# A depthwise convolution by 8x16-pixel patches on four column tiles, with the side columns loaded through GpSimd's queue

**Profiler page.** The page is one execution under the profiler, slowest core; times in us unless marked ns, Lnnn a source line. Parts: engine busy times, 40 slices in busy tenths (PEclk is TensorE's granted clock), DMA queues, the critical chain, the costliest instruction groups (busy, mean ns, idle before and its releaser), DMA issues. The chain is left out here.

```text
span 1402.0 us, 41556 instructions
## 1 busy us (share of the span) xinstructions
PE 1306.5 (93%) x14567; PEld 1136.4 (81%) x14567; DVE 1214.8 (87%) x2357; ACT 869.8 (62%) x1551; POOL 414.2 (30%) x375
## 2 busy tenths in 40 slices
PE   4999999999995999999999999999999989999998
PEld 3888888888875988999889998899988975666665
DVE  4877877877876999999999999999999967888887
ACT  3666666666654866668666686666866634454544
POOL 3444344444331111011111111101111005666666
PEclk8999999999998999999999999999999999999999
DMA  5466767677678878766777667876678343777774
GB/s 140 145 202 218 223 193 223 195 226 217 196 215 228 186 181 203 186 157 158 185 201 188 158 157 184 201 189 157 158 182 200 94 145 119 212 216 212 214 215 137
DMA packets 266239, 259.94 MB, mean 185 GB/s; under 512 B 13920, under 2 KB 227168, under 8 KB 260064
## 3 DMA queue, kind: packets, MB, share of 16 engines
q1 hardware_dynamic: 266208, 259.54, 67.3%
HBM read 158.82 MB, written 100.66 MB: 185 GB/s over the span
## 5 line engine op out<-in xcount | busy, mean ns | idle before, releaser
L730 PE MATMUL ps_dw<-raw_hi,hankel_hi 128*128 128x256 f32 x1152 | 348.1, 302 | 23.0 <-DVE raw_lo L895 9.6
L732 PE MATMUL ps_dw<-raw_hi,hankel_lo 128*128 128x256 f32 x1152 | 332.1, 288 | 0.0
L731 PE MATMUL ps_dw<-raw_lo,hankel_hi 128*128 128x256 f32 x1152 | 331.7, 288 | 0.0
L730 PEld LDWEIGHTS ps_dw<-raw_hi,hankel_hi 128*128 128x128 f32 x1152 | 220.7, 192 | 32.5 <-issue 32.3
L895 DVE TENSOR_TENSOR raw_lo<-raw_stage,raw_hi 128x256 fp32r<-128x256 f32 x384 | 233.9, 655 | 12.3 <-ACT raw_hi L833 7.4
L833 ACT CAST raw_hi<-raw_stage 128x512 fp32r<-128x512 f32 x192 | 228.1, 1189 | 9.6 <-DMA raw_stage<-raw_qkv 9.6
L731 PEld LDWEIGHTS ps_dw<-raw_lo,hankel_hi 128*128 128x128 f32 x1152 | 220.7, 192 | 0.0
L732 PEld LDWEIGHTS ps_dw<-raw_hi,hankel_lo 128*128 128x128 f32 x1152 | 220.3, 191 | 0.0
L1184 POOL TENSOR_TENSOR q_scaled_lo<-q_scaled,q_scaled_hi 128x512 fp32r<-128x512 f32 x128 | 161.1, 1280 | 130.3 <-ACT q_scaled_hi L1151 130.3
L891 DVE TENSOR_TENSOR hankel_lo<-hankel,hankel_hi 128x768 fp32r<-128x768 f32 x192 | 186.2, 970 | 8.3 <-ACT hankel_hi L828 8.2
L828 ACT CAST hankel_hi<-hankel 128x768 fp32r<-128x768 f32 x192 | 161.1, 840 | 4.4 <-DVE dw_v L965 3.4
(11 more groups left out here) (161 smaller groups left out, 2949.5 us busy)
## 6 DMA issues: line engine op xcount, KB each, us to landing
raw_stage<-raw_qkv SPq DMA_DIRECT2D x48, 1024.0 KB, 8.7
raw_qkv<-raw_stage SPq DMA_DIRECT2D x45, 1024.0 KB, 5.4
hankel<-in_taps SPq DMA_DIRECT2D x96, 292.0 KB, 5.8
hankel<-in_taps SPq DMA_DIRECT2D x96, 290.0 KB, 6.6
x_in<-in_x SPq DMA_DIRECT2D x64, 256.0 KB, 3.1
x_steps<-x SPq DMA_DIRECT2D x64, 256.0 KB, 2.1
q_aggregated<-raw_stage SPq DMA_DIRECT2D x256, 64.0 KB, 2.0
raw_stage<-q_aggregated SPq DMA_DIRECT2D x64, 256.0 KB, 3.4
```

The source lines that it names most:

```text
L730: pe.matmul(out, hankel_hi[k][:, c, at], raw_hi[k][:, c, :, tiles], start=m == 0, stop=False)
L731: pe.matmul(out, hankel_hi[k][:, c, at], raw_lo[k][:, c, :, tiles], start=False, stop=False)
L732: mm = pe.matmul(out, hankel_lo[k][:, c, at], raw_hi[k][:, c, :, tiles], start=False, stop=m == 2)
```

**Starting point.**

- time, median of 3: 1403.52 us
- profiled execution: 1403.78 us
- its span: 1402.0 us
- PE (TensorE matmul) busy: 1306.5 us, 93%
- DVE (VectorE) busy: 1214.8 us, 87%
- ACT (ScalarE) busy: 869.8 us, 62%
- POOL (GpSimd) busy: 414.2 us, 30%
- moved by DMA: 259.94 MB, mean 185 GB/s

**Reference program.**

```python
x = a + softmax_attention(a) * Wp[0]                      # first layer, rows of 64 pixels
qkv = einsum('oc,bchw->bohw', w_qkv, x)                   # 384 channels
dw  = conv(qkv, w_dw, padding=2, groups=384)              # 5x5, one filter per channel
agg = einsum('goi,bgihw->bgohw', w_pw, dw grouped by 8)   # 48 groups of 8 channels
q, k, v = split(concat([qkv, agg]));  q, k = relu(q), relu(k);  v = [v, 1]
kv  = einsum('bhnd,bhne->bhde', k, v);  out = einsum('bhnd,bhde->bhne', q, kv)
out = out[..., :-1] / (out[..., -1:] + 1e-15)
x = x + batchnorm(einsum('oc,bchw->bohw', w_proj, out))
```

**Change tried.** The pixel layout changes: a lane (partition) of raw `qkv` is a fixed place within an 8x16-pixel patch. For each head and kind a window of four column groups is loaded from DRAM, each with 8x4 output pixels and their border of 2 (64 lanes hold the 8 rows of 8 columns, 32 the two rows above and the two below; 96 of 128 are used). The convolution of one channel is then four fp32 matmuls of 128x32 bands by 256 columns, one on each column tile of 32. The splits of raw data and taps are gone, and so are the taps' wide matrices. Whole rows and most borders are loaded by the queue of SyncE in 12 DMAs for each kind; the side columns, in runs of 384 bytes, by GpSimd's queue in 6. Stage A takes `v1` out of the staging tile on GpSimd, no longer from PSUM on ScalarE and VectorE; a step now holds a patch column of one image and a set holds four images. `k*v` is summed on four column tiles, with a state for each image. Mixed `q` is stored in four DMAs for a head where there were sixteen.

```diff
+        SPANS = ((1, 0, 8), (2, 0, 8), (3, 0, 6), (0, 2, 6))
+        SIDES = ((BELOW, 0, 0, BAND), (ABOVE, BR // 2 - 1, BAND, -BAND))
+        def load_core(sp, h, s):
+            for g, w, cols in SPANS:
+                sp.dma_start(window[s][CORE + w * BR:CORE + (w + cols) * BR, g, :],
+                             raw_rows(raw_dram, h, s, (4 * g - 2 + w) * BR, 0, [[ROW, cols * BR], [1, ROW]])).then_inc(core_loaded[s], 16)
+        def load_edges(sp, h, s):
+            for g, w, cols in SPANS:
+                for side, row, to, move in SIDES:
+                    sp.dma_start(window[s][edge(side, w, cols), g, to:to + ROW - BAND], ...).then_inc(edge_loaded[s], 16)
+        def load_side(eng, h, s, left):
+            g, w, row, to, frm = (0, 0, P - 2 * BR, RUN, 0) if left else (3, 6, 0, 0, RUN)
+            runs = window[s][:, g, :].rearrange("p (i t) -> p i t", i=SETS)[:, :, to:to + 3 * RUN]
+            eng.dma_start(runs[CORE + w * BR:CORE + (w + 2) * BR],
+                          raw_rows(raw_dram, h, s, row, frm, [[ROW, 2 * BR], [4 * RUN, SETS], [1, 3 * RUN]])).then_inc(side_loaded[s], 16)
+            for side, first, at, move in SIDES:
+                eng.dma_start(runs[edge(side, w, 2), at:at + SETS - 2, :], ...).then_inc(side_loaded[s], 16)
...
             def convolve(h, s, k):
-                pe.wait_ge(taps_lo_done, pair + 1)
-                pe.wait_ge(raw_lo_done, pair + 1)
+                if k == 0:
+                    pe.wait_ge(taps_loaded[s], 16 * (h + 1))
+                    pe.wait_ge(core_loaded[s], 16 * CORE_LOADS * (h + 1))
+                    pe.wait_ge(edge_loaded[s], 16 * EDGE_LOADS * (h + 1))
+                    pe.wait_ge(side_loaded[s], 16 * SIDE_LOADS * (h + 1))
                 for c in range(2):
-                    for m in range(3):
-                        pe.matmul(out, hankel_hi[k][:, c, at], raw_hi[k][:, c, :, tiles], start=m == 0, stop=False)
-                        pe.matmul(out, hankel_hi[k][:, c, at], raw_lo[k][:, c, :, tiles], start=False, stop=False)
-                        mm = pe.matmul(out, hankel_lo[k][:, c, at], raw_hi[k][:, c, :, tiles], start=False, stop=m == 2)
+                    for g in range(QUADS):
+                        mm = pe.matmul(ps_dw[k % 2][g * QUADRANT:(g + 1) * QUADRANT, c, :], bands[s][:, at:at + QUADRANT],
+                                       pixels, start=True, stop=True)
...
@@ GpSimd, for each head and kind @@
+                    for left in (True, False):
+                        load_side(pool, hl, sl, left)
...
@@ GpSimd, stage A, for each step @@
+                    for t in range(STEP_TILES):
+                        put = pool.tensor_tensor(v1[:, jk % 2, t, :, 0:QUADRANT]..., values[:, t, :, :, jk]..., zeros..., ALU.add)
...
@@ before the first head @@
+            for s in range(KINDS):
+                dve.memset(window[s][:, 0:2, :], 0.0).then_inc(window_zeroed[s], 1)
+            for s in range(KINDS):
+                pool.memset(window[s][:, 2:4, :], 0.0).then_inc(window_zeroed[s], 1)
```

More of the change, by code:

```diff
@@ L56 @@
 KVE = D + 1
-TAPS_ROW = 4 * P
 QUADRANT = 32
-TAPS_FIRST = W + W - 3
-TAPS_END = 5 * W + W - 3 + 5
+BR, BC = 8, 16
+BLOCKS = W // BC
+TAP = 5
+ROW = TILES * D
+RUN = D * 4
+BAND = 2 * SET_TILES * D
+CORE, BELOW, ABOVE = QUADRANT, 0, P - QUADRANT
 STAGE = GROUPS * SET_TILES * D
-BLOCKS = 3 * ROWS
 CHUNKS = SETS // 4
@@ L104, in load_x, with raw_rows @@
 def load_x(sp, args, keep, it, j):
-    sp.dma_start(keep["x_in"][:, j, :], args["x"][bass.ds(it // 2, 1), :, bass.ds(it % 2 * UNROLL * STEP + j * STEP, STEP)]
+    sp.dma_start(keep["x_in"][:, j, :], args["x"][bass.ds(it % 2 * UNROLL + j, 1), :, bass.ds(it // 2 * STEP, STEP)]
                  .rearrange("a c t -> (a c) t")).then_inc(keep["x_loaded"][j], 16)
 def load_taps(sp, args, keep, h, s):
[L113 to L117, removed]
+    sp.dma_start(keep["bands"][s][:], args["bands"][bass.ds(s * HEADS + h, 1), :, :].rearrange("g p t -> (g p) t")).then_inc(keep["taps_loaded"][s], 16)
+def raw_rows(raw_dram, h, s, row, at, dims):
+    return bass.AP(raw_dram[:].tensor, ((s * HEADS + h) * P + row) * ROW + at, dims)
 def store_raw(sp, keep, raw_dram, it, first, end, stored):
@@ L399, in slot @@
                             rows = slice(g * QUADRANT, (g + 1) * QUADRANT)
-                            mm = pe.matmul(ps_kv[rows, 0:KVQ], k1[:, jk % 2, t, rows], v1[:, jk % 2, t, g, :],
-                                           start=jk == 0 and t == 0, stop=jk == UNROLL - 1 and t == STEP_TILES - 1)
+                            mm = pe.matmul(ps_kv[rows, jk * KVQ:(jk + 1) * KVQ], k1[:, jk % 2, t, rows], v1[:, jk % 2, t, g, :],
+                                           start=t == 0, stop=t == STEP_TILES - 1)
                     mm.then_inc(kv_mm, 1)
@@ L489, in x_lower, with slot @@
                 pool.tensor_tensor(x_lo[:, j % 2, :], x_in[:, j, :], x_hi[:, j % 2, :].bitcast(F32), ALU.subtract).then_inc(x_lo_done, 1)
-            def slot(it, j):
+            def slot(it, j, odd):
                 a = UNROLL * it + j
-                (ia, ja), (ib, jb) = back(it, j, -1, UNROLL), back(it, j, 1, UNROLL)
+                (ia, ja), (ib, jb), (ik, jk) = (back(it, j, lag, UNROLL) for lag in (-1, 1, 3))
+                if within(ik, SETS):
+                    pool.wait_ge(even_out, 2 * (a - 2))
+                    pool.wait_ge(odd_out, 2 * (a - 2))
+                    if past(a, 5):
+                        pool.wait_ge(kv_mm, a - 4)
+                    half = STAGE * (odd if j == UNROLL - 1 else 1 - odd)
+                    values = stage[:, half + 2 * HEADS * P:half + 3 * HEADS * P].rearrange("p (g t d i) -> p t g d i", t=BLOCKS, d=D, i=UNROLL)
+                    zeros = spread(keep["consts"][:, ZERO:ZERO + D], 1, HEADS)
+                    for t in range(STEP_TILES):
+                        put = pool.tensor_tensor(v1[:, jk % 2, t, :, 0:QUADRANT].rearrange("p q (g d) -> p q g d", d=D),
+                                                 values[:, t, :, :, jk].rearrange("p (q g) d -> p q g d", q=QUADS),
+                                                 zeros.rearrange("p (q g) d -> p q g d", q=QUADS), ALU.add)
+                    put.then_inc(v1_done, 1)
                 if within(ia, SETS):
@@ L497, in slot @@
                     pool.wait_ge(x1_hi_done, a)
-                    pool.tensor_tensor(x1_lo[:, jb % 2, :], x1[:, jb, :], x1_hi[:, jb % 2, :].bitcast(F32), ALU.subtract).then_inc(x1_lo_done, 1)
+                    pool.tensor_tensor(blocked(x1_lo[:, jb % 2, :]), by_row(x1[:, jb, :]), blocked(x1_hi[:, jb % 2, :].bitcast(F32)),
+                                       ALU.subtract).then_inc(x1_lo_done, 1)
             x_lower(0, 0)
-            for j in range(UNROLL):
-                slot(0, j)
-            with pool.Fori(1, SETS - 1) as it:
+            for it in range(2):
                 for j in range(UNROLL):
[L505 to L508, removed]
+                    slot(it, j, it)
+            with pool.Fori(1, SETS // 2 - 1) as r:
+                for odd in range(2):
+                    for j in range(UNROLL):
+                        slot(2 * r + odd, j, odd)
+            for it in range(SETS - 2, SETS):
+                for j in range(UNROLL):
+                    slot(it, j, it % 2)
+            for j in range(3):
+                slot(SETS, j, 0)
         @block.vector
@@ L587, in phase_b @@
         staged = [keep["stage"][:, i * PART:(i + 1) * PART] for i in range(2 * KINDS)]
[L588 to L599, removed]
+        dw = [staged[s].rearrange("p (i c t) -> p i c t", c=D, t=SET_TILES) for s in range(2)]
+        q_agg, k_agg = (staged[i].rearrange("p (i t) -> p i t", t=P) for i in (2, 3))
+        dw_v = keep["stage"][:, 4 * PART:4 * PART + KVE * TILES].rearrange("p (c t) -> p c t", t=TILES)
+        window = [sb(f"window{s}", [P, QUADS, TILES * D]) for s in range(KINDS)]
+        bands = keep["bands"]
+        pw = [sb(f"pw_diag{s}", [P, P]) for s in range(2)]
+        pw_hi, pw_lo = sb("pw_diag_hi", [P, P], F32R), sb("pw_diag_lo", [P, P], F32R)
         dw_t = [sb(f"dw_t{i}", [P, 4, P]) for i in range(2)]
         dw_hi, dw_lo = ([sb(f"dw_t_{half}{i}", [P, 4, P], F32R) for i in range(2)] for half in ("hi", "lo"))
-        q_agg, k_agg = (staged[KINDS + i].rearrange("p (i t) -> p i t", t=P) for i in (1, 2))
-        kv_prod = sb("kv_prod", [P, 3, P])
         kv_sum = sb("kv_sum", [P, B, KVE])
@@ L615, in phase_b @@
         taps_loaded = keep["taps_loaded"]
+        core_loaded = [sem(f"core_loaded{s}") for s in range(KINDS)]
+        edge_loaded, side_loaded = ([sem(f"{name}_loaded{s}") for s in range(KINDS)] for name in ("edge", "side"))
+        window_zeroed = [sem(f"window_zeroed{s}") for s in range(KINDS)]
         q_stored = sem("q_stored")
[L617 to L620, removed]
+        ones_set = sem("ones_set")
+        pw_ready = sem("pw_ready")
         dw_mm, dw_out = sem("dw_mm"), sem("dw_out")
[L622 removed]
```

(126 more changed lines are left out.)

236 lines of the change are left out of this document (112 added, 124 removed).

**Predicted.** DMA was to bound stage B at 38 us a head. From 1403 us: 80 saved over 16 heads, 15 given back at the stage's start, 10 gained in stages A and C, about 1328 us; range 1240 to 1415.

**After the run.** New time over old: 1.0656, so slower.

The kernel takes 1495.26 us (median of 4 runs, 1489.18 to 1501.0) against 1403.17 before (4 runs as well): a ratio of 1.0656, 95% interval 1.0613 to 1.0699. Where a run fell in the slower of the chip's two states, the medians and ratios in this document leave it out. The profiled execution of after has a span of 1487.4 us.

| span, us | stage A | stage B | stage C | whole |
|---|---|---|---|---|
| before | 427.1 | 731.6 | 243.3 | 1402.0 |
| after | 479.1 | 761.5 | 246.8 | 1487.4 |
| difference | +52.0 | +29.9 | +3.5 | +85.4 |

What follows compares the result with a forecast made beforehand.

Steps and rivals of the forecast that it cites:

- 38 were forecast: Stage B: 38 us for a head, DMA-bound, with gaps and GpSimd's issue of 18 side DMAs; 16 times 5 saved, 80 us.
- should have gained 65: Stage B: 80 us saved over 16 heads, less 15 us given back at the start of the stage.
- DMA becomes the limit: Stage B: DMA takes over as limit from VectorE and TensorE; a head moves about 10.4 MB against 7.8.
- 7.9 MB of long rows a head move at 330 GB/s, in 24 us: Stage B loads: rate taken from earlier peaks of 350 to 418 GB/s, ascribed to 8 KB rows of raw data.
- The 2.4 MB of other packets: Stage B: a head's short packets at 200 GB/s, 12 us; earlier bursts with short packets ran at 180 to 240.
- SyncE's issues cost nothing: Stage B: no term for SyncE's issue time; only GpSimd's own issue of 18 side DMAs a head was counted.
- Stages A and C would gain 10 us: Stages A and C: lose or gain some 10 us, summed as gain; v1 copies beside matmuls, q read in longer runs.
- VectorE and ScalarE leave the limit: Stage B: with the splits gone, neither engine binds; VectorE had been busy 668 of 685 us.
- Four column tiles run side by side, 0.5 to 0.6 us for a channel: Stage B, TensorE: four fp32 matmuls of 256 columns overlap; some 13 us for 24 channels, 25 us a head in all.
- The strongest way to the other side: Stage B: GpSimd's six side loads lag, 17 us a kind; stage B 816 us, kernel about 1530; slower overall 0.17.
- Clearing and the larger first loads cost 15 us: Start of stage B: clearing three windows and larger first loads give back 15 us.

**Why the prediction was wrong.**

The prediction was 1328 us; the kernel took 1495. The main cause is twofold. In stage B the convolution did leave the compute engines, but its loads met a DMA system at 225 GB/s: a head took 45.3 us where 38 were forecast, and stage B lost 30 us where it should have gained 65. In stage A `x1`, the first layer's output, is now cast in patch order, on the chain to TensorE's next matmuls: the stage ended at 479.1 us, against 427.1 before the change, and with the cast and its subtraction back in row order and all else as changed (the pixels then lie in other lanes) it ended at 425.5, and the kernel took 1439.8 us.

**DMA becomes the limit: right. 7.9 MB of long rows a head move at 330 GB/s, in 24 us: wrong, and this step failed most.** They moved at 228 GB/s of their packets' time, which makes 34.7 us. The 2.4 MB of other packets were put at 200 GB/s and moved at 201. The rate of 330 wasn't too high for the kernel before, whose 8 KB rows moved at 360 onto 128 partitions; it was carried over to other targets and other company. With 38 us instead of 45.3 the 13 middle heads would have been 95 us shorter. Two edits bring the rate back in part. Without the side loads, 8% of the bytes of a head, the kernel took 1355.4 us, 140 less, and the long rows moved at 269 GB/s. With the same DMAs written to partitions spread over all 128 (the windows then hold other data than the convolution needs), it took 1378.0 us, 117 less, at 272 GB/s. With both it took 1344.9 us, only 150 less, at 298 GB/s. So side loads beside the long rows and few neighbouring target partitions each cost rate. Whether it is the shortness of the side loads' runs, their targets or a second queue as such stays open, and so does what happens inside the DMA system.

**SyncE's issues cost nothing: a term that the prediction left out without a reason.** Its 39 loads and 4 stores of a head filled 43.1 of 45.8 us in the kernel as changed, without one wait for a semaphore, the stores with 12.7 of them; in the run with both edits they filled 33.0 of 35.7. So a head with this list of DMAs takes about 36 us at least, as far as these runs go, and the gains of the two edits are cut off there: that their times don't add up doesn't show that they act on one thing.

**Stages A and C would gain 10 us: wrong by 65 us.** It looked at the copies of `v1` that move to GpSimd, which are indeed free, and not at the access patterns of what stayed. ScalarE's cast went from 621 to 1172 ns and GpSimd's subtraction from 1275 to 1535: 0.81 us, and TensorE waits for this pair once in each of 64 steps, which makes 52 us. The staging copies got slower by as much (552 to 857 ns, 475 to 884) and cost nothing: they were still as slow in the run in which the stage ended at 425.5 us. The patterns write floats 16 or 32 bytes apart. By the Trainium skill, "SBUF — State Buffer", section "Specifications (TRN2)", a line holds 16 bytes and full bandwidth wants at least two hits in it; the slower writes agree with that. Stage C lost 3.5 us.

**VectorE and ScalarE leave the limit: right.** VectorE's busy time in stage B fell from 668 of 685 us to 220 of 717.

**Four column tiles run side by side, 0.5 to 0.6 us for a channel: right at the full clock.** Two channels, 16 instructions in the trace, took 1.07 us. After 6.75 us of waiting for a load they took 1.93. TensorE was busy 329 of the 500 us from 550 on, 30 us for a head where the prediction estimated 25. The engine's granted clock was 0.80 on average in stage B and 0.50, the lower of its two levels (1.2 GHz), in the 2 us from 884.7 us; this didn't set the end, as TensorE waited for DMA 217 us between 550 and 1180.

**The strongest way to the other side, GpSimd's queue too slow for the side loads, 17 us for each kind (q, k or v) of a head, 1530 us: luck in part.** It named transfers that matter and came within 35 us of the time, by the wrong mechanism. The side loads landed 7.8 and 8.9 us after their issue, no later than the rows (8.4 and 12.1). Issuing took GpSimd 585 to 613 ns a DMA, 11 us of a head's 45. Issued by ScalarE the side loads left the others at 221 GB/s, as before (224), and the kernel took 1567.8 us, because single issues held ScalarE for up to 10.3 us and stopped its own work.

**Clearing and the larger first loads cost 15 us: too little.** TensorE stood still 21.6 and then 17.3 us at the start of stage B where it had stood 9.6 and 3.5, which is 26 us more.

**What to carry to other kernels.**

When a layout changes, price every instruction whose pattern changes, in each stage, and look which of them ends a wait on the limiting engine: here two of four slower ones cost 52 us and two cost none. When work moves from the engines to DMA, take the rate from a stretch with the same mix of transfers and the same target partitions: 8 KB rows moved at 360 GB/s in one kernel and at 228 in the next. Price small loads by what they do to the others: leaving out 8% of the bytes gave 140 us, twice their share of the DMA engines' time. Add up the issues of each queue for a head or a step, and look whether the issuing engine ever waits: an engine that never does may itself be the limit. A queue on an engine that also computes is free only as long as its issues don't have to wait.

**What the runs showed of the hardware that was not expected.**

- The target partitions of a DMA matter beside other traffic. The same loads from the same sources, written to spread partitions, raised the rate from 224 to 269 GB/s between 550 and 1050 us. Without side loads beside them the long rows went from 269 to 298 GB/s of their packets' time, and the kernel gained only 10 us, with SyncE's issues nearly filling the head.
- Issuing can be a limit: in the run without side loads and with spread rows, SyncE's issues filled 33.0 of a head's 35.7 us, and in the kernel as changed 43.1 of 45.8. By the Trainium skill, "DMA: Bandwidth & Descriptors", section "Issuing engines are not separate DMA queues", the time that a sequencer takes to initiate a DMA is usually small relative to the DMA itself; at 39 window and band DMAs and 4 stores in a head it was not.
- The same runs of 384 bytes went as packets of 992 bytes on average from GpSimd's queue and of 361 from ScalarE's, and the other queue's packets ran equally slow beside both (224 and 221 GB/s).
- An issue of ScalarE's queue took 0.62 to 0.67 us as a rule (medians) and up to 10.3 us while the DMA engines were 0.95 busy; GpSimd's took 0.57 to 0.73 us throughout, with the engines full.
- A cast of 128x512 on ScalarE took 1174 ns with writes 32 bytes apart, and 620 in one run; a copy of 128x384 from PSUM took VectorE 857 ns with writes 16 bytes apart and 552 in runs of 8 floats.
